# Attention scores from float32 rows in 32-partition lanes, two heads at once, in place of bf16 product rows moved by DMA

## The edit

The bf16 parts, the DMAs that moved rows and the split of the maxima are gone. Four heads share one float32 tile: each has a lane of 32 partitions, with its 16 dimensions and rows for bias, mask and maximum. The projection writes these lanes directly, since the weights come padded (each of four groups is 256 x 256, and is projected for itself); one pass of VectorE (keys) and one of ScalarE (queries) evacuates a group. A job of scores is a float32 matmul for each of two heads, each over its own lane of 32 rows and into its own bank; a job fills two banks. There are 32 such tiles for the maxima and 32 for the exponentials, five slots later; one VectorE instruction takes the maxima of two heads (1024 scores a partition). The maxima come into a padded tile, are turned by four float32 transposes a pair, and are added to the queries by VectorE. Three pairs of banks are handed round by a table; a job waits until the job that had its pair before has been read. The weights are scaled to int16 by GpSimd and clipped in one VectorE pass, in place of ScalarE's sign and VectorE's two passes. x is loaded in another layout, and once more for the last addition. In the tail, both halves keep their order.

```diff
+PAIRS = H // 2
+TILES = PAIRS * TT
+KEY_LAG = 5
+VALUES_LAG = 7
+SLOTS = TILES + KEY_LAG
+UNITS = 8
...
+PROJECT_SLOT = {5: 1, 11: 2, 19: 3}
...
+TURN_Y_SLOT = 33
...
+def ring_table():
+
+    table, last, turns = {}, {}, [0]
+
+    def add(job, pair=None):
+        if pair is None:
+            pair = turns[0] % 3
+            turns[0] += 1
+        table[job] = (pair, last.get(pair))
+        last[pair] = job
+
+    add(("project", 0))
+    for slot in range(SLOTS):
+        if slot < TILES:
+            add(("max", slot))
+        if slot >= KEY_LAG:
+            add(("keys", slot - KEY_LAG), None if slot < TILES else slot % 2)
+        if slot in PROJECT_SLOT:
+            add(("project", PROJECT_SLOT[slot]))
+        if slot == V_SLOT:
+            add(("values", 0))
+    return table, last
+
+
+RING, RING_LAST = ring_table()
...
+        q_l, k_l = sb("q_l", [P, GROUPS, T]), sb("k_l", [P, GROUPS, T])
+        q_max = sb("q_max", [P, 2, T])
+        pad = sb("pad", [P, 2, TT, P])
...
+        ring = ctx.enter_context(nc.psum_tensor("ring", [P, 6, 512], F32))
...
+                sp.dma_start(xs[:], x[0].rearrange("(p k) t -> p k t", k=CT)).then_inc(x_loaded, 16)
+                load_wqk(0)
+                load_wqk(1)
+                sp.dma_start(wv_sb[:], wv.rearrange("(p k) c -> p k c", k=CT)).then_inc(wv_loaded, 16)
                 load_weight(0, 0)
+                load_wqk(2)
                 load_weight(0, 1)
-                sp.wait_ge(rows_ready, 1)
-                sp.wait_ge(aux_ready, 1)
-                sp.dma_start(k_rows[R_BIAS:R_MAX], aux_rows).then_inc(aux_moved, 16)
...
+                def take(job):
+
+                    if RING[job][1]:
+                        job_done(pe, RING[job][1])
+                    return banks(job)
...
-                def max_scores(head, i):
+                def max_scores(n):
+
+                    pair, i = n // TT, n % TT
+                    at = take(("max", n))
+                    if pair % 2 == 0 and i == 0:
+                        pe.wait_ge(k_evac, pair // 2 + 1)
+                        pe.wait_ge(q_evac, pair // 2 + 1)
+                    for j in range(2):
+                        rows = lane(2 * (pair % 2) + j)
+                        mm = pe.matmul(at[:, j], q_l[rows, pair // 2, P * i:P * (i + 1)], k_l[rows, pair // 2], start=True, stop=True)
+                    mm.then_inc(max_ready, 1)
...
+                def key_scores(n):
+
+                    pair, i = n // TT, n % TT
+                    at = take(("keys", n))
+                    pe.wait_ge(q_max_ready, pair + 1)
+                    for j in range(2):
+                        rows = lane(2 * (pair % 2) + j)
+                        mm = pe.matmul(at[:, j], k_l[rows, pair // 2, P * i:P * (i + 1)], q_max[rows, pair // 2 % 2], start=True, stop=True)
+                    mm.then_inc(st_ready, 1)
...
+                project(0)
+
+                for slot in range(SLOTS):
+                    if slot < TILES:
+                        max_scores(slot)
+                    if slot % TT == 0 and 0 < slot <= TILES:
+                        if slot == TT:
+                            pe.wait_ge(consts_ready, 1)
+                            pe.wait_ge(ident_step, 3)
+                        if slot == MEAN_SLOT + 1:
+                            pe.wait_ge(mean_step, 1)
+                        if slot == MAKE_Y_SLOT + 1:
+                            pe.wait_ge(y_ready, 1)
+                        turn_rows(slot // TT - 1)
+                    n = slot - VALUES_LAG
+                    if n >= 0 and n // TT % 2 == 1:
+                        values(n // TT // 2, n % TT)
+                    if slot >= KEY_LAG:
+                        key_scores(slot - KEY_LAG)
+                    if slot in PROJECT_SLOT:
+                        project(PROJECT_SLOT[slot])
+                    if slot == V_SLOT:
+                        project_values()
+                    if slot in TURN_SUMS_SLOT:
+                        pe.wait_ge(q_max_ready, slot // TT)
+                        turn_sums(TURN_SUMS_SLOT[slot])
                     if slot == MEAN_SLOT:
+                        pe.wait_ge(o_divided, 1)
                         mean_weight(0)
-                    if slot < 0:
-                        if slot == 1 - LAG:
-                            pe.wait_ge(k_masked, UB)
-                            pe.wait_ge(q_left, UB)
-                        if slot > -LAG:
-                            idle(st[:, 3], 2)
...
+                    if slot == TURN_Y_SLOT:
+                        pe.wait_ge(q_max_ready, PAIRS)
+                        turn_y(0)
+                        turn_inv(0)
+                        pe.wait_ge(inv_back, 1)
...
+                def keys_evac(g):
+
+                    dve.wait_ge(k_ready, g + 1)
+                    if g == 0:
+                        dve.wait_ge(mbx_ready, 1)
+                    dve.scalar_tensor_tensor(out=k_l[:, g], in0=banks(("project", g))[:, 0], scalar=consts[:, 0:1], in1=mbx[:],
+                                             op0=ALU.add, op1=ALU.mult).then_inc(k_evac, 1)
...
+                    pair, i = n // TT, n % TT
+                    dve.wait_ge(max_ready, n + 1)
                     if i == 0:
-                        ge(dve, max_split, head - 1)
-                    dve.tensor_reduce(negmax[:, head % 2, i:i + 1], sm[:, i % 2], AX, ALU.max,
-                                      negate=True).then_inc(sm_read, 1)
-
+                    first = 2 * LANE * (pair % 2) + R_MAX
+                    dve.tensor_reduce(pad[:, pair % 2, i, first:first + LANE + 1:LANE], banks(("max", n)), AX, ALU.max,
+                                      negate=True).then_inc(max_read, 1)
...
+                def add_rows(pair):
+
+                    rows, g = slice(2 * LANE * (pair % 2), 2 * LANE * (pair % 2 + 1)), pair // 2
+                    dve.wait_ge(rows_turned, pair + 1)
+                    dve.wait_ge(q_evac, g + 1)
+                    ge(dve, st_ready, TT * (pair - 3))
+                    dve.tensor_tensor(q_max[rows, g % 2], q_l[rows, g], side[rows], ALU.add).then_inc(q_max_ready, 1)
...
+                def clip_weight(i, n):
+
+                    part = w_quant[i][n // 2][:, halves_of_chunk(n)]
+                    dve.wait_ge(w_scaled[i], PIECES * (n + 1))
+                    dve.tensor_scalar(part, part.bitcast(I16), 1.0, -1.0, ALU.min, ALU.max).then_inc(w_ready[i], 1)
...
+                def exps(n):
+
+                    act.wait_ge(st_ready, n + 1)
+                    ge(act, pv_done, TT * ((n // TT) // 2 - 1) + n % TT + 1 if n >= UNITS else 0)
+                    act.activation(probs[:, n % UNITS], banks(("keys", n)), ACT.Exp).then_inc(exp_done, 1)
...
+                        pool.tensor_scalar(w_quant[i][n // 2][:, cols].bitcast(I16), raw[:, i, n // 2, cols], wstat[:, i, 2:3], 0.0,
+                                           ALU.mult, ALU.add).then_inc(w_scaled[i], 1)
```

More of the change, by code:

```diff
@@ L35, with build @@
 WCOLS = T * F // P // WCH
-LAG = 3
-Q_PART = (0, 0, 0, 2, 1, 1)
+HALF = WCOLS // 2
+R_BIAS, R_NEG, R_MAX = 16, 17, 18
+NPROD = 6
 K_PART = (2, 1, 0, 0, 0, 1)
[L42 to L55, removed]
+PAIRS = H // 2
[5 more added lines that the diff above has]
+PROJECT_SLOT = {5: 1, 11: 2, 19: 3}
+V_SLOT = 7
+SUMS_EVAC_SLOT = {16: 0, 24: 1, 32: 2}
+TURN_SUMS_SLOT = {17: 0, 25: 1, 35: 2}
+MEAN_SLOT = 19
+MAKE_Y_SLOT = 27
+TURN_Y_SLOT = 33
+W1_SUMS_SLOT = {3: 0, 4: 1, 9: 2, 10: 3, 13: 4, 14: 5, 17: 6, 18: 7}
+W2_SUMS_SLOT = {26: 0, 28: 1, 30: 2}
+W1_CLIP_SLOT = {22 + n: n for n in range(2 * WCH)}
+BIG = float(np.array([0x714A0000], np.uint32).view(np.float32)[0])
 EPS = 1e-5
 ROUND = 1.5 * 2.0 ** 23
[L60 to L64, removed]
 PIECES = 2
 DVE_SUMS = 5
-DVE_HALVES = 4
 TQ = 4
-WARM = 10
-REWARM = 6
-def build(nc, x, mask, wq, wk, wv, bias, w1, b1, ln_g, ln_b, w2, b2, out):
+WARM = (8, 8)
+def ring_table():
[18 more added lines that the diff above has]
+RING, RING_LAST = ring_table()
+def build(nc, x, mask, wqk, wv, bias, w1, b1, ln_g, ln_b, w2, b2, out):
     with ExitStack() as ctx:
@@ L127, in build @@
[L127 to L150, removed]
@@ L159, in build @@
[L159 to L168, removed]
@@ L169, in build, with unit @@
-        mask_loaded, aux_loaded = sem("mask_loaded"), sem("aux_loaded")
+        w1q = [w1_sb[:, c] for c in range(WCH)]
+        w2_flat = [raw[:, 0, c // 2].bitcast(BF16)[:, WCOLS * (c % 2):WCOLS * (c % 2 + 1)] for c in range(WCH)]
+        w_quant = [w1q, w2_flat]
+        w2q = [chunk.rearrange("p (k t) -> p k t", t=T) for chunk in w2_flat]
+        y_junk = abs_out[:, 0:T]
+        o_sb = q_l[:, 0:UB]
+        def unit(i):
+            return probs[:, 2 * i:2 * i + 2].rearrange("p u a t -> p (u a t)")
@@ new lines, in build @@
+        h_pre = [raw[:, 0, 2], unit(0)]
+        h = [raw[:, 0, 3], unit(1)]
+        h_round = [wqk_sb[:].rearrange("p g k c -> p (g k c)"), unit(2)]
```

(190 more changed lines are left out.)

532 lines of the change are left out of this document (140 added, 392 removed).

## What the kernel has to compute

```python
# x: (8, 256, 512), 16 heads of 16 dimensions, 512 positions
Q, K, V = (proj(Wq), proj(Wk), proj(Wv))                   # float32
att = jnp.einsum('bhqd,bhkd->bhqk', Q, K) * (1.0 / math.sqrt(Dh))
att = att + b[0]
att = att * m + (1.0 - m) * NEG_INF                        # m: mask over keys
att = jax.nn.softmax(att, axis=-1)
y = jnp.einsum('bhqk,bhkd->bhqd', att, V)                  # then laid out (B, C, T)
h = silu(bitlinear158(y, w1, b1))                          # 512 -> 2048
h = gelu(h, approximate=False)
h = layer_norm(h, ln_g, ln_b)
out = x + bitlinear158(h, w2, b2)                          # 2048 -> 512
# bitlinear158: rows by their rms, rounded to 8 bits by the row's largest;
# weights scaled by 1 / mean(|w|), rounded and clipped to -1, 0, 1
```

## Baseline

| | before |
|---|---|
| time, median of 2 runs | 150.77 us (146.82 to 154.72) |
| time of the profiled execution | 148.08 us |
| its span (slowest core; all cores) | 146.2 us (138.3 to 146.2) |
| busy TensorE matmuls, VectorE, ScalarE, GpSimd | 111.2, 100.7, 95.5, 67.9 us |
| the chain that ended last, by engine | PE 42%, DMA 20%, VectorE 14%, SyncE's queue 9% |
| VectorE: maxima of the scores (L630), 64 | 42.2 us |
| ScalarE: exponentials (L893), 32 | 32.4 us |
| TensorE: scores for the maxima (L321), for the exponentials (L334) | 24.6, 19.6 us |

### Profiler output for the unedited kernel

How to read it: one execution, slowest core, us unless ns; L and a number is a source line. 1 busy time by engine, 2 the same in 40 slices (tenths; PEclk the granted TensorE clock), 3 DMA queues, 4 the chain that set the end, 5 groups by cost and what they waited for, 6 DMA issues and landing times.

```text
span 146.2 us, 1953 instructions; the slowest of 8 cores (138.3 to 146.2 us)
## 1 busy us (share of the span) xinstructions
PE 111.2 (76%) x613; PEld 43.1 (30%) x623; DVE 100.7 (69%) x183; ACT 95.5 (65%) x131; POOL 67.9 (46%) x136
## 2 busy tenths in 40 slices
PE   6439995069886569958999999999929908388891
PEld 2123751012221122312333234444312303044450
DVE  5526623067996777963788966994599799789912
ACT  3000589307477788935989898984897689859630
POOL 8960363203222544770656253100799992798000
PEclk9955999855799999995999999999995995999999
DMA  4699999496599979794000000049800000000021
GB/s 115 124 137 226 329 244 208 106 336 238 191 215 141 134 138 230 117 338 167 5 1 2 1 5 1 5 114 208 258 0 2 0 0 0 0 0 0 0 76 72
DMA packets 8509, 16.39 MB, mean 112 GB/s; under 512 B 1284, under 2 KB 4756, under 8 KB 7732
## 3 DMA queue, kind: packets, MB, share of 16 engines
q1 hardware_dynamic: 7972, 15.49, 43.1%
q0 software_dynamic: 240, 0.66, 2.2%
q10 hardware_dynamic: 288, 0.13, 0.8%
HBM read 12.46 MB, written 0.52 MB: 89 GB/s over the span
## 4 chain that ended last, share of the span: by engine, by line
PE 42%; DMA 20%; DVE 14%; SPq 9%; POOL 5%; ACT 4%; issue 3%; DVEq 0%; POOLq 0%; ACTq 0%
DMA q_rows<-max_row 7%; PE sm L321 7%; DMA k_rows<-probs 7%; PE pv L350 6%; PE st L334 6%; DMA probs<-wk 6%; DVE negmax L630 5%; PE st L306 4%; SPq L224 4%; PE st L516 4%; SPq L219 3%; PE misc L350 2%; PE misc L543 2%; DVE probs L787 2%; PE sm L381 2%
## 5 line engine op out<-in xcount | busy, mean ns | idle before, releaser
L630 DVE TENSOR_REDUCE negmax<-sm 128x1 f32<-128x512 f32 x64 | 42.2, 686 | 17.7 <-PE sm L321 14.6
L893 ACT ACTIVATE probs<-st 128x1024 f32<-128x1024 f32 x32 | 32.4, 1024 | 12.2 <-PE st L334 11.5
L321 PE MATMUL sm<-k_rows,q_rows 128*128 128x512 bf16 x58 | 24.6, 432 | 8.4 <-DMA k_rows<-probs 5.7
L1063 POOL TENSOR_SCALAR raw<-raw,wstat 128x512 f32<-128x512 f32 x32 | 24.4, 777 | 8.1 <-DVE wstat L649 8.1
L334 PE MATMUL st<-q_rows,k_rows 128*128 128x512 bf16 x63 | 19.6, 393 | 6.5 <-DMA q_rows<-max_row 5.5
L1046 POOL CAST max_parts<-negmax 128x4 bf16<-128x4 f32 x16 | 3.0, 188 | 33.2 <-DVE negmax L630 33.2
L873 ACT ACTIVATE spare<-raw 128x1024 bf16<-128x1024 f32 x11 | 11.5, 1047 | 8.2 <-DMA raw<-w 8.2
L412 PE MATMUL sm<-zeros 128*128 128x512 bf16 x37 | 12.2, 478 | 4.9 <-ACT probs L958 3.7
L350 PE MATMUL pv<-probs,vone 128*32 128x256 f32 x192 | 15.2, 399 | 0.0
L321 PEld LDWEIGHTS sm<-k_rows,q_rows 128*128 128x128 bf16 x64 | 6.4, 102 | 27.0 <-DVE negmax L630 15.7
L306 PE MATMUL st<-xs,probs 128*128 128x512 f32 x16 | 9.8, 771 | 4.4 <-DMA probs<-wk 4.4
(11 more groups left out here) (157 smaller groups left out, 191.1 us busy)
## 6 DMA issues: line engine op xcount, KB each, us to landing
raw<-w SPq DMA_DIRECT2D x8, 1024.0 KB, 7.8
k_rows<-probs SPq DMA_DIRECT2D x11, 128.0 KB, 5.5
q_rows<-probs SPq DMA_DIRECT2D x8, 128.0 KB, 4.9
q_rows<-ln_g SPq DMA_DIRECT2D x1, 1024.0 KB, 7.8
k_rows<-ln_b SPq DMA_DIRECT2D x1, 1024.0 KB, 10.4
xs<-x SPq DMA_DIRECT2D x1, 512.0 KB, 4.0
q_rows<-probs POOLq DMA_DIRECT2D x4, 128.0 KB, 7.9
out<-raw SPq DMA_DIRECT2D x2, 256.0 KB, 2.4
```

The lines of the kernel that those rows point to most:

```text
L321: pe.matmul(sm[:, i % 2], q_rows[:, o, hl, P * i:P * (i + 1)], k_rows[:, o, hl], start=True, stop=True).then_inc(sm_ready, 1)
L630: dve.tensor_reduce(negmax[:, head % 2, i:i + 1], sm[:, i % 2], AX, ALU.max, negate=True).then_inc(sm_read, 1)
L893: act.activation(probs[:, head % (2 * GH), 2 * half:2 * half + 2], st[:, 2 * half:2 * half + 2], ACT.Exp).then_inc(exp_done, 1)
L1063: pool.tensor_scalar(piece(i, n, p), piece(i, n, p), wstat[:, i, 2:3], ROUND, ALU.mult, ALU.add).then_inc(w_scaled[i], 1)
```

## Measured

Change in run time: +29.1%.

| | before | changed |
|---|---|---|
| median of the runs | 146.75 us (10 runs, 146.14 to 154.72) | 189.79 us (11 runs, 188.16 to 191.99) |
| ratio, with its 95% interval | | 1.291 (1.285 to 1.296) |
| profiled execution, span of the slowest core | 146.2 us | 186.4 us |

Beside the experiments further down the kernel before took 154.0 us, because in nearly every execution two to four cores had a granted clock near 0.78 where the others had 0.92, so the experiments are compared with the changed kernel.

A forecast was written before the change was run, and what follows sets the result against it. TensorE, with 88 us of work, was taken to bound the stretch with scores, VectorE and ScalarE no longer. 14.5 + 84 + 15 + 34.5 = 148 us, plus 1.9 for the time over the span: 150 us, range 140 to 161.

The forecast's parts named there:

- The start shrinks by 15 us, to 14.5: Until the first scores: weights land at 9.4 us, four projection matmuls take about 3.4, one evacuation follows; 14.5 us for 29.7.
- A score job costs 0.85 us if its two lanes run together: Stretch with scores: a float32 job takes 0.85 us at full clock, for 0.54 with two bf16 matmuls; 64 jobs are 55 us.
- Four lanes may run at once and hide up to 20 us: Stretch with scores: maxima and exponentials adjacent in the queue mostly use different lanes, so overlap may hide up to 20 us.
- The clock: Stretch with scores: a score job was priced at full clock, 0.85 us; no time was set aside for a halved clock.
- The other TensorE work in the stretch is 33 us: TensorE besides score jobs, in the stretch with scores: values 12 us, the other projections 13.6, turned maxima and the rest 8.
- All else adds 16 us, round trips and a wait near the end, for 84 us in the stretch: Until the last score: round trips through three bank pairs and a wait near slot 33 lose part of the hiding; 84 us.
- Behind the last score 3.8 us go: Tail: 15 us for 17.9 until the second half's product, then 34.5 us for 35.4.
- The direction, slower: Whole kernel: slower by over 2% had chance 0.43, faster by over 2% 0.33, within 2% 0.24.
- The rival that only two lanes ever run together: Score jobs: four lanes never overlap, and the kernel takes 160 us; no chance of its own was given.

## Afterwards

### Why the forecast missed: TensorE's float32 scores and projections in the stretch with scores

The forecast was 150 us, 3 us above the kernel before; the changed kernel took 189.8. A job below is one piece of the scores: a float32 matmul for each of two heads, each in a lane of 32 rows.

**Main cause.** The change made TensorE the limit of the stretch in which the scores are made, with slow work. Scores from float32 lanes cost 1.06 us for two heads' tiles of 128 x 512, where the same lanes in bf16 cost 0.32; there are 64 such jobs. With bf16 operands in the same lanes, and nothing else changed, the kernel took 166.9 us instead of 189.8; with that, a single projection for all heads, and idle matmuls that keep the clock up in the last waits, it took 150.3 us, against 187.8 for the changed kernel measured beside it and 146.75 for the kernel before. In the stretch with scores (63.2 us before, 112.2 us after) TensorE's part of the chain that ended last went from 31.5 to 89.8 us, while all other work and waits on it fell from 31.6 to 22.5. About 14 of the 89.8 us are what a halved clock added (an estimate, worked out below).

Point by point:

- *The start shrinks by 15 us, to 14.5.* Right in kind: the first scores came at 17.6 us instead of 29.7. The clock was at its upper level there and the four matmuls of the first projection took 4.07 us, not far from the 3.4 forecast, but they began at 12.6 us, not at 9.4: warming matmuls (8 of them, 3.52 us) stood in the queue behind a setup that waited for the small bias load, 4.28 us, which the forecast had left out. 3 us lost.
- *A score job costs 0.85 us if its two lanes run together.* They do run together. The size held only between jobs of one shape (0.86 us). After the product with the values, a transpose or a wait, a job took 1.06 us. The Trainium skill states in "TensorEngine Tiling (Array Packing)", Tiling Modes, Key Properties, that changing the tiling mode drains TensorE; the trace is in line with that, with 1.06 us after another shape and 0.86 after the same, but no run shows that the drain is the cause.
- *Four lanes may run at once and hide up to 20 us.* This step failed. Four lanes do run at once, and two jobs then took 1.07 us where two in the same lanes took 1.91; the Trainium skill has four row tiles 3.07 times as fast as one after the other ("TensorE: Matmul & The Clock Gate", Measured speedup vs the span model), and the trace agrees in direction. But only 12 pairs of the 64 jobs ran so, and the order of the queue would allow 17. That is worth 8 to 13 us (an estimate: 12 times the difference between 1.07 us and two jobs of 0.85 or of 1.06), and the other jobs paid up to 0.2 us each for the change of shape. Of the forecast's 54.4 us (64 jobs at 0.85), 51.9 stood on the chain: 20 us of hiding became 2.5, with the halved clock in it.
- *The clock.* This step failed too: the forecast took full clock for all of the stretch and had no term for it, and it is the largest part of the miss. On the slowest core the clock was granted at 0.5 (1.2 GHz) from 24.0 to 30.8, 44.5 to 51.3 and 112.7 to 133.2 us, 31 us of the stretch. Ahead of each fall TensorE had waited in part: it was busy for 0.77 of the 2 us from 22 on, idle from 43.4 on, and busy for 0.94 of the 2 us from 110 on. Work at half clock took twice as long (a score job 2.08 us, a product with the values 1.86). 27.7 us of TensorE's chain fell into these times, so about 14 us are the clock's (an estimate: half). With idle matmuls in the last of these waits the clock held there, and the kernel took 184.0 us.
- *The other TensorE work in the stretch is 33 us.* Nearly right at full clock: 37.9 us were on the chain, of which about 5 are the clock's by the same estimate: projections 16.3, values 13.9, turned maxima 3.7, other transposes 4.1. The projections of the other three groups of heads count in full: with one projection instead of four, core 1's span fell from 185.9 to 171.7 us, 12.9 of it in the stretch.
- *All else adds 16 us, round trips and a wait near the end, for 84 us in the stretch.* 22.5 us of the chain in the stretch are not TensorE's: 7.1 for maxima, 5.3 for exponentials and weight sums, 4.8 of issue, and the evacuations and small steps of the last wait. With both readers halved (and a start that was 6 us late) the kernel still took 185.1 us, so they were not what set the pace; at an equal clock they were worth 5 to 6 us. They follow close behind, since of 41 us of TensorE work that bf16 scores took off the chain, 21 came back as other work and waits.
- *Behind the last score 3.8 us go.* 3.3 us came instead (56.6 us for 53.3). The first product began at a halved clock, and it was 18.8 us to the second half's product instead of the 15 forecast; there the clock was at half again, and four tiles of the product took 9.1 us instead of 6.5.

The misses are 3.1 us at the start, 28.2 in the stretch with scores, and 3.8 and 3.3 behind it: 38.4 us over the span that was forecast, 148, which gives the 186.4 measured. The 28.2 us in the stretch are TensorE's chain, 89.8 us where 68 were forecast (88 less 20 hidden), and 22.5 us of all else where 16 were. Of TensorE's 21.8 us too much, about 14 are the clock's and the other 8 are hiding that did not come. The direction, slower, was the one with the greatest chance, but with 0.43 only. The rival that only two lanes ever run together was priced at 160 us, 94 in the stretch; it gave the score jobs about what they took (54.4 us for 51.9), and it too left out the clock, and all but 6 of the 22.5 us of other work.

### What to carry to other kernels

A product with a depth of 16 does not get cheap in float32 by putting it into a lane: two heads' tiles in float32 lanes took 0.86 to 1.06 us, where two bf16 matmuls with the parts stacked over 128 rows took 0.43 to 0.54, so before such an exchange multiply the number of jobs by the time of one in the new type and lay it beside the waits it removes (here 58 us of TensorE on the chain for 9 us of the rest). Two jobs in four lanes came to 0.53 us a job, about the bf16 price, so it also pays to count how many jobs the queue's order puts side by side in different lanes: here it was 12 pairs of 32. An order that pairs them all was not tried. Before padding a projection into lanes, count its matmuls: four groups of four float32 matmuls came in place of two groups of four, and three of them stood in the loop. And look at each core of an experiment, since a part worth 11 to 15 us on six cores can be hidden from the kernel's time by the clock of the other two.

### What was not expected of the hardware

- Four lanes of float32 from two jobs ran in the time that two lanes took (1.07 and 1.06 us), with no edit made for it. All such pairs stood side by side in the queue and used different lanes; there were 12 on each core.
- A copy of four numbers by VectorE took 7.35 us while GpSimd filled 128 x 8192 float32 in the run with halved readers; in the changed kernel this step of the chain is 0.17 us. The Trainium skill says that, against an instruction of VectorE in a two-port mode, one of the two engines gets the pair of ports that they share for the whole of its instruction, and that the other then blocks fully ("SBUF — State Buffer", SBUF: two separate sides); the trace agrees: the fill ran from 4.44 to 11.37 us and the copy ended at 11.40. The first line of the chain below is that run's, the second stands for the same step in the changed kernel:

```profile
4.05 7.35 DVE crow L530
```

```profile
5.54 0.17 DVE crow L529
```

- Cores that ran the same program differed by 15 us: with one projection for all heads their spans were 168.7 to 184.0 us, with mean clocks of 0.837 and 0.785. Between the first score and the first product the clock was at half for 28 us on the one and 52 us on the other, and this took 98.4 and 110.1 us.
- The clock stayed at half while TensorE had hardly a gap: from 118.9 to 133.2 us of the changed kernel it was busy for 14.2 of 14.3 us, at 0.5 all the while.
